# Attention row sums: one matmul group for two key-tile steps, with the exponentials of the key tiles added on VectorE first

## What was changed

In a step without a diagonal block (`is_full`) VectorE adds the 128x1024 exponentials of the second key tile to those of the first and writes the sum to a new buffer PSB. The four row-sum matmuls of such a step are left out; behind the value matmuls of two such steps, `sums` issues four matmuls of 128x32 by 512 on PSB, two for each step. They wait for the later step's addition. The addition of step k-1 stands in the order behind the scores entry of step k. ScalarE waits for the additions before it overwrites a buffer. The scratch space for dynamic DMA is set to 4096 bytes.

```diff
+def is_full(k):
+    return 0 <= k < NQUAD and QUADS[k][3] < 4 * QUADS[k][1]
+FULL = [0] * (NQUAD + 1)
+for _k in range(NQUAD):
+    FULL[_k + 1] = FULL[_k] + is_full(_k)
...
         if is_diag(k - 1):
             out.append(("mk", k - 1))
+        if is_full(k - 1):
+            out.append(("ps", k - 1))
...
-    nc = bass.Bass("TRN2", target_bir_lowering=False)
+    nc = bass.Bass("TRN2", target_bir_lowering=False, dynamic_dma_scratch_size=4096)
...
+        PSB = sb("PSB", [128, 2, 2, 512], BF16)
...
+                if is_full(k):
+                    return
                 for m in range(2):
                     off = k_off(c, j + m)
                     for h in range(2):
                         g = 2 * h + (m if c else 0)
                         i = e.matmul(PS[32 * g:32 * g + 32, D_BANK, off:512], ONES[:, 0:32],
                                      ptile(k)[:, 2 * m + h, off:512],
-                                     start=(j == 0 and (m == 0 or c > 0)),
+                                     start=(j == 0 and c == 0 and m == 0),
                                      stop=(j + m >= end - (1 if c else 0)))
                 i.then_inc(p_pv, 1)
+            def sums(k):
+                e.wait_ge(v_ps, FULL[k + 1])
+                for h in range(2):
+                    for q in (k - 1, k):
+                        g = 2 * h + q % 2
+                        i = e.matmul(PS[32 * g:32 * g + 32, D_BANK, :], ONES[:, 0:32], PSB[:, q % 2, h, :],
+                                     start=(QUADS[k - 1][3] == 0), stop=False)
+                        if h:
+                            i.then_inc(p_pv, 1)
...
                     for v in valued(k):
                         values(v)
+                    if is_full(valued(k)[-1] if valued(k) else -1):
+                        sums(valued(k)[-1])
...
+                elif kind == "ps":
+                    k = en[1]
+                    e.wait_ge(a_ex, 2 * k + 2)
+                    if FULL[k] > 1:
+                        e.wait_ge(p_pv, max(q for q in range(k - 1) if is_full(q) and q % 2 == k % 2) + 1)
+                    p = ptile(k)
+                    e.tensor_tensor(PSB[:, k % 2, :, :], p[:, 0:2, :], p[:, 2:4, :], ALU.add).then_inc(v_ps, 1)
...
                         if k > LAG:
                             e.wait_ge(p_pv, k - LAG)
+                        if k > LAG and FULL[k - LAG]:
+                            e.wait_ge(v_ps, FULL[k - LAG])
```

More of the change, by code:

```diff
@@ L686, in build_program @@
         v_mk = sem("v_mask")
+        v_ps = sem("v_pairsum")
         v_oe = sem("v_oevac")
```

## The program it belongs to

```
x = x + 0.5 * ffn(layernorm(x))
x = x + causal_attention(layernorm(x))     # 16 heads of 64, T = 2048
x = x + 0.5 * ffn(layernorm(x))

ffn(x):  w = top-2 softmax gate weights; out = x @ W_shared.T + (sum of w) * (x @ W_expert.T) + bias
attention: q, k, v, p are 1024 x 1024 projections with bias
           y = softmax(q k^T / 8, causal) v ;  out = y @ Wp.T + bp
```

## Where the time went without the edit

| | |
|---|---|
| time, median of 3 runs | 1230.12 us (1226.62 to 1232.6) |
| span of the profiled execution, slowest core | 1230.6 us (cores 1218.8 to 1230.6) |
| TensorE (PE) busy | 1144.3 us, 93% |
| VectorE (DVE) busy | 699.1 us, 57% |
| ScalarE (ACT) busy | 740.6 us, 60% |
| GpSimd (POOL) busy | 533.1 us, 43% |
| chain that ended last | PE 76%, DVE 9%, issue 6%, DMA 3%, ACT 2% |
| of it, row-sum matmuls (L1053) | 5% |
| mean granted TensorE clock, slowest core | 0.982 |

### Its profile

The page is one execution under the profiler, slowest core; times in us unless marked ns, Lnnn a source line. Parts: engine busy times, 40 slices in busy tenths (PEclk is TensorE's granted clock), DMA queues, the critical chain, the costliest instruction groups (busy, mean ns, idle before and its releaser), DMA issues.

```text
span 1230.6 us, 28817 instructions; the slowest of 8 cores (1218.8 to 1230.6 us)
## 1 busy us (share of the span) xinstructions
PE 1144.3 (93%) x9038; PEld 444.0 (36%) x9038; DVE 699.1 (57%) x1239; ACT 740.6 (60%) x937; POOL 533.1 (43%) x794
## 2 busy tenths in 40 slices
PE   4779988988999999999999999999999989999997
PEld 2334433333333333333333333333333333333343
DVE  6674777765556356445535654457555555455465
ACT  3352233556677677677667556576777757776711
POOL 5623654246146224504612626435718162625352
PEclk9799999999999999999999999999999989999999
DMA  9979657796366357537534655645665573637142
GB/s 281 327 247 295 174 145 165 197 240 143 110 159 187 104 154 199 139 111 186 158 105 117 176 125 181 179 125 149 187 190 133 193 225 110 208 97 239 29 153 86
DMA packets 206760, 206.93 MB, mean 168 GB/s; under 512 B 127251, under 2 KB 171795, under 8 KB 206614
## 3 DMA queue, kind: packets, MB, share of 16 engines
q1 hardware_dynamic: 198560, 200.85, 58.9%
q10 hardware_dynamic: 8054, 4.25, 1.2%
HBM read 117.23 MB, written 66.85 MB: 150 GB/s over the span
## 4 chain that ended last, share of the span: by engine, by line
PE 76%; DVE 9%; issue 6%; DMA 3%; ACT 2%; SPq 2%; POOL 1%; DVEq 0%; ACTq 0%; POOLq 0%
PE PS L1103 48%; PE PS L1022 11%; PE PS L1045 11%; PE PS L1053 5%; DVE BNS L1183 2%; PE PS L1167 1%; DMA ATT<-wte 1%; DVE VST L1265 1%; DMA XC<-x 1%; DVE PT L1290 1%; DVE QKS L1254 1%; DVE XC L1239 1%; ACT PT L1394 1%; SPq L954 1%; DVE XN L1212 1%
## 5 line engine op out<-in xcount | busy, mean ns | idle before, releaser
L1394 ACT ACTIVATE PT<-PS,MB 128x1024 bf16<-128x1024 f32 (+3 forms) x428 | 401.5, 989 | 147.0 <-PE PS L1022 146.3
L867 POOL TENSOR_TENSOR SQ<-QKS 128x256 bf16<-128x256 bf16 x256 | 166.2, 672 | 237.2 <-DVE QKS L1254 200.5
L1103 PE MATMUL PS<-XT,WQKV 128*128 128x512 bf16 x1024 | 243.8, 384 | 6.5 <-DVE QKS L1254 4.2
L1103 PE MATMUL PS<-WF,XT 128*128 128x512 bf16 x1024 | 247.2, 386 | 2.7 <-DVE VST L1265 1.2
L1394 ACT ACTIVATE ATT<-PS,MB 128x1024 bf16<-128x1024 f32 x212 | 193.8, 965 | 65.1 <-PE PS L1022 64.8
L881 POOL TENSOR_TENSOR OTT<-OS,RR 128x256 bf16<-128x256 f32 x124 | 89.4, 742 | 321.4 <-ACT RR L1405 321.4
L1022 PE MATMUL PS<-ATT 64*128 64x512 bf16 (+3 forms) x1280 | 182.0, 353 | 4.4 <-ACT PT L1394 3.3
L837 POOL TENSOR_TENSOR XC<-XC,BF 128x256 f32<-128x256 f32 x192 | 137.2, 747 | 58.2 <-DVE XN L1212 58.2
L1103 PEld LDWEIGHTS PS<-XT,WQKV 128*128 128x128 bf16 x1024 | 92.3, 98 | 138.8 <-issue 44.5
L1103 PEld LDWEIGHTS PS<-WF,XT 128*128 128x128 bf16 x1024 | 92.7, 99 | 135.0 <-issue 43.0
L1103 PE MATMUL PS<-WQKV,XT 128*128 128x512 bf16 x512 | 123.7, 381 | 8.2 <-DVE VST L1265 7.0
(11 more groups left out here) (107 smaller groups left out, 1072.8 us busy)
## 6 DMA issues: line engine op xcount, KB each, us to landing
XC<-x SPq DMA_DIRECT2D x30, 512.0 KB, 7.0
x1d<-XC SPq DMA_DIRECT2D x30, 512.0 KB, 5.1
XC<-x1d SPq DMA_DIRECT2D x18, 512.0 KB, 7.1
out<-XC SPq DMA_DIRECT2D x18, 512.0 KB, 3.4
ATT<-qd SPq DMA_DIRECT2D x64, 128.0 KB, 4.0
ATT<-kd SPq DMA_DIRECT2D x16, 512.0 KB, 5.4
ATT<-vd SPq DMA_DIRECT2D x16, 512.0 KB, 6.3
od<-OTT SPq DMA_DIRECT2D x62, 128.0 KB, 2.8
```

Of the source, the lines that this page charges most:

```text
L867: i = e.tensor_tensor(SQ[:, m % 8, f], q[:, f], q[:, f], ALU.mult)
L1103: m = e.matmul(sbank(en), a, b, start=(dc == 0), stop=(dc == DCN - 1))
L1394: e.activation(ptile(k)[:, 2 * m:2 * m + 2, off:512], PS[:, S_BANK + 2 * m:S_BANK + 2 * m + 2, off:512], AF.Exp, bias=MB[:, u // HPN, hp % ...
```

## Forecast, written ahead of the run

The prediction took TensorE to bound the kernel (93% busy, 76% of the last chain). Fewer row-sum matmuls -21, waits +23 and later evictions +4 gave +6 us: 1235 us, range 1210 to 1257.

## On the chip

New time over old: 1.0762, so slower.

The changed kernel takes 1323.74 us (median of 5, 1322.42 to 1367.58) against 1231.67 us for the kernel before: the ratio is 1.0762, 95% interval 1.0738 to 1.0786. It is 92 us slower, where 1235 us was forecast. The longest run, 1367.58 us, is of a slower state, with one die at a granted clock of 0.91 to 0.92 and the other at 0.97 to 0.98; it is left out of the ratio.

The account below looks back on a forecast made before the run.

Parts of the forecast that it names:

- 96 groups of row-sum matmuls fewer: TensorE, steps without a diagonal block: halving their row-sum groups, 0.22 us each, takes 21 us off the path.
- waits for the additions: TensorE at a pair's sums: waits for the later step's addition at some 40% of 96 pairs, 0.6 us each, 23 us.
- later evictions: VectorE evictions come later, with only two banks for the products; costs 3 to 5 us more.
- the masks of the kernel before: VectorE masks, half as long, made value matmuls wait 9 times, 9.3 us in all; basis for the estimate of waits.
- one pair from the timeline before: Eviction and statistics precede the addition, which would end near 855.0; TensorE would wait about 1.5 us.
- The addition was estimated at 1.2 us: VectorE: 192 additions of 128x1024 at 1.2 us each, 230 us in all, mostly hidden.
- VectorE's load by itself: The additions take VectorE from 57% to some 75% busy; most of that hides.
- The rival of the prediction: ScalarE's gaps let additions mostly finish before TensorE arrives: waits under 5 us, about 1213 us; faster by over 0.5%: chance 0.36.

## Afterwards

### Why the prediction was wrong

The forecast was 1235 us, between 1210 and 1257: 21 us off TensorE's path for 96 groups of row-sum matmuls fewer, 23 us of waits for the additions, 4 us for later evictions. The measured time is 1323.74 us. The term that failed is the waits.

**The main cause.** The change made TensorE wait for VectorE at most pairs of steps. The matmuls that sum the rows of a pair are issued right behind the pair's value matmuls and need the addition of the pair's later step, which VectorE reaches late, since it takes its work in a fixed order and evictions, statistics and normalisations stand ahead of the addition. The trace of the changed kernel has 85.0 us in 76 waits at this place. With the same matmuls and the same additions, but sums that read a constant tile and so don't wait, the kernel took 1219.86 us instead of 1323.74: the wait is worth 104 us. Everything else in the change together is a gain of 0.7% (ratio 0.9932, 0.9906 to 0.9957).

**The mechanism was named, its size was off by nearly four times.** The prediction put waits at 40% of the 96 pairs, of 0.6 us each, 23 us. They came at 79% of the pairs, of 1.12 us each, 85 us, and cost 104. Three things went wrong in that step.

- It leaned on the masks of the kernel before, which are also VectorE operations on exponentials and made the value matmuls wait only 9 times, 9.3 us in all. The masks have more time. In `valued(k)` the last two steps of a unit, the only ones with a diagonal block, get their value matmuls two steps later (`[k - LAG]` for m < 2). In a pair without a diagonal block the later step gets them one step later (`[k - LAG, k - LAG + 1]`). The rare waits for the masks say little of an operation with one step less. When the sums were moved one step later, so that the additions had as much time as the masks, 4 waits of 4.1 us in all were left.
- It had worked out one pair from the timeline before, got a wait of 1.5 us there, and then set that pair aside with the words that VectorE is emptier elsewhere. What matters isn't VectorE's mean share of busy time (57%) but what stands ahead of the addition in its order. Of the 96 additions that end a pair, 76 came too late, and in 57 of these a statistic, a normalisation or a gate operation stood right ahead of it. Between the end of its exponentials and the start of the addition 2.2 us passed on average in these 76 pairs, and VectorE was busy for 96% of that time (63% over the whole span): 60 us of evictions, 74 of statistics, normalisations and gate operations, 25 of other additions. An addition begun at once would have been in time in every pair, since by the start of its last value matmul TensorE comes to the sums at least 1.29 us after the exponentials end. That VectorE's work gathers just there is argued from the order alone: evictions follow the products that TensorE finishes just before the scores.
- The addition was estimated at 1.2 us, from a float32 operation of 1.23 us and from the masks, whose mean was 632 ns for half as many elements. It took 0.81 us on average, 0.68 to 0.69 us undisturbed. The masks' mean misled as well: single ones took 0.40 and 0.43 us in the kernel before. This error made the forecast worse for the change than it should have been, and hides how far the count of waits was off. The Trainium skill (VectorE: DVE Perf Modes, The perf-mode tier table) gives two-input bf16 operations twice the rate of float32. The trace agrees: 1024 bf16 elements took 0.69 us, 1024 float32 elements 1.23 us.

**A wait costs more than its idle time.** The forecast had each wait cost what TensorE stands idle. In the trace of the changed kernel TensorE also shows 1153.6 us busy, against 1127.0 us in the run without the wait, for the same 8654 matmuls. Part of this is the clock. These are spans and mean granted clocks of the slowest core and of the dies, after the change:

```profile
core 5: 1324.2 us, clock 0.973
...
die 0 (median of its cores): 1316.6 us, clock 0.978
die 1 (median of its cores): 1317.2 us, clock 0.978
```

and without the wait:

```profile
core 5: 1218.3 us, clock 0.984
...
die 0 (median of its cores): 1213.0 us, clock 0.989
die 1 (median of its cores): 1215.8 us, clock 0.988
```

Between 400 and 1200 us the mean clock was 0.97 after the change and 1.00 without the wait. In this stretch it fell from 2.4 to 1.2 GHz 11 times after the change, each time during a wait at the sums of 1.6 to 2.7 us or at most 1.6 us after one; without the wait it never fell there. On the slowest core (1 - 0.973) x 1324.2 = 36 us of full clock are missing, against (1 - 0.984) x 1218.3 = 19 us: 16 us more, an upper bound, since some falls into idle time. The table by stretch of the kernel after shows one such place (PE, PEld, DVE, ACT, POOL busy, then the granted clock, the DMA share and GB/s):

```profile
880.00:890.00 10.00, 8.31 (x68) 3.02 (x64) 6.31 (x11) 6.18 (x10) 4.36 (x6) 1.00 0.26 104
890.00:900.00 10.00, 7.05 (x55) 2.47 (x54) 6.97 (x11) 5.74 (x7) 5.35 (x8) 0.89 0.57 127
900.00:910.00 10.00, 7.64 (x46) 2.39 (x44) 7.09 (x10) 4.03 (x4) 6.92 (x10) 0.84 0.54 87
910.00:920.00 10.00, 10.00 (x89) 3.74 (x88) 4.92 (x11) 4.49 (x7) 1.13 (x2) 0.75 0.06 15
920.00:930.00 10.00, 6.75 (x41) 2.08 (x40) 4.97 (x15) 4.42 (x7) 1.41 (x2) 0.83 0.61 196
```

TensorE was busy for 8.3, 7.1 and 7.6 of 10 us, between waits of over 2 us, and the clock went from full (2.4 GHz) to a mean of 0.75, which mixes stretches at 2.4 and 1.2 GHz, and stayed low into a stretch where it was busy throughout. The kernel before had a clock of 1.00 in the same part of its work. The Trainium skill (TensorE: Matmul & The Clock Gate, Terms) puts the penalty at the time spent at the lower level times the share of clock taken, which is how the 16 us are formed.

The other part is that the last matmuls before a wait run out with nothing behind them. A matmul of 512 columns takes 0.38 us to its end (mean 379 to 385 ns), while without the wait the sums start 0.21 us after the start of the last value matmul; when nothing may start, some 0.17 us are laid open and counted as busy. Times 76 that is an estimated 13 us. 16 and 13 us cover the 27 us of extra busy time about; no run separates the two.

**The gain was a little smaller than the sum.** The forecast had 96 groups of row-sum matmuls of 0.22 us each, 21 us. With these groups gone and neither wait nor additions the kernel took 1215.92 us, 14 us less than before (10 to 18). Why a third of the gain stays away isn't settled.

**VectorE's load by itself was harmless, as forecast.** The prediction had 3 to 5 us for later evictions. The additions alone, with all matmuls as before the change, gave 1237.35 us, 0.6% more (1.0031 to 1.0087), some 7 us, and added to the halved matmuls they cost 4 us, which is hardly clear of the noise. So what fell isn't the view that VectorE has room for the work; it is the view that it can deliver at the moment it is asked.

**The rival of the prediction** (additions mostly done before TensorE comes, 1213 us) is near what the change would be without the wait: 1219.86 us. Moving the sums one step later, behind the next scores, took the waits from 85 to 4 us and the time to 1244.33 us. That shows the cause a second way, and also that this place isn't free: against the run without the wait the scores waited 8 us more for ScalarE, and value matmuls and sums, each alone between other kinds of matmul, hold TensorE 0.11 us longer together. With the sums there the kernel is still 1.2% slower than before the change.

### What to carry to other kernels

When work moves from a bound engine to one with idle time, first ask when its result is due, and what the giving engine's order puts ahead of it at that moment; the mean share of busy time doesn't answer this. Another operation on the same engine that is rarely waited for is evidence only if it has the same distance to its reader, so compare the distances in the issue order first. A version whose reader takes constant data in place of the result gives a wrong output, but it keeps all work and shows, by how late each result lands, what the wait will cost.

### What the runs showed of the hardware

- The additions slowed GpSimd, which wasn't thought of. With the additions alone GpSimd was busy 575.8 us against 533.1 before, at the same 794 instructions; without the wait it was 575.7 us with the additions and 532.5 without them. The other way round, 38 of the 96 additions that end a pair took more than 0.95 us instead of 0.69. In the run without the wait 54 of all 192 additions were that long, and by its spans, which are rough, GpSimd was at work during the whole of each. The Trainium skill (SBUF — State Buffer, Who interferes with whom) says that a VectorE operation with two SBUF inputs contends with GpSimd's reads; these numbers agree with it.
- Waits of TensorE of 0.2 to 3 us at 76 places, 85 us in all, went with a mean granted clock of 0.973 on the slowest core against 0.984 without them, though TensorE was still busy for 87% of the span. Between 400 and 1200 us the clock fell to 1.2 GHz 11 times, always at such a wait, of 1.6 to 2.7 us; in the run without the waits it stayed at 2.4 GHz.
